# Two written-out norms of a four-layer graph network, applied by GpSimd instead of ScalarE

### What does this kernel compute?

```python
def _layernorm(x, axis=-1, eps=1e-05):
    m = jnp.mean(x, axis=axis, keepdims=True)
    v = jnp.var(x, axis=axis, keepdims=True)
    return (x - m) / jnp.sqrt(v + eps)

x = _layernorm(x + _L0_gnn_ref(x, adj, L0_gnn_W), axis=-1)
x = _layernorm(x + _L1_gnn_ref(x, adj, ...), axis=-1)
x = _layernorm(x + _L2_gnn_ref(x, adj, nodemask, ...), axis=-1)
x = _layernorm(x + _L3_gnn_ref(x, adj, ...), axis=-1)
return x
```

### Which lines change?

The two norms are applied by GpSimd, as (x - mean) * root with both as columns, behind the inverse roots of the stage and ahead of the residual add of layer 0. ScalarE's two instructions, VectorE's `nb` and its semaphore are gone. The first norm's result, the output's and their semaphores keep their places for those that wait for them.

```diff
@@ gpsimd, behind the inverse root of stage s - 1 @@
+                if (g := at(s, NORM0)) is not None:
+                    t = col(g + STAT[0])
+                    pool.wait_ge(rstd_done, g + STAT[0] + 1)
+                    gp.tensor_scalar(x[:, g, :], x[:, g, :], mv[:, ROW[0], t, 0:1], rstd[:, ROW[0], t:t + 1],
+                                     ALU.subtract, ALU.mult).then_inc(norm0_done, 1)
+                if (g := at(s, OUT)) is not None:
+                    t = col(g + STAT[3])
+                    pool.wait_ge(rstd_done, g + STAT[3] + 1)
+                    gp.tensor_scalar(x[:, g, :], x[:, g, :], mv[:, ROW[3], t, 0:1], rstd[:, ROW[3], t:t + 1],
+                                     ALU.subtract, ALU.mult).then_inc(out_done, 1)
@@ scalar @@
-                if (g := at(s, OUT)) is not None:
-                    t = col(g + STAT[3])
-                    act.wait_ge(nb_done, g + STAT[3] + 1)
-                    sc.activation(x[:, g, :], x[:, g, :], ACT.Identity, bias=nb[:, 0, t:t + 1],
-                                  scale=rstd[:, ROW[3], t:t + 1]).then_inc(out_done, 1)
-                if (g := at(s, MIX1)) is not None:
...
-                if (g := at(s, NORM0)) is not None:
-                    t = col(g + STAT[0])
-                    act.wait_ge(nb_done, g + STAT[0] + 1)
-                    sc.activation(x[:, g, :], x[:, g, :], ACT.Identity, bias=nb[:, 1, t:t + 1],
-                                  scale=rstd[:, ROW[0], t:t + 1]).then_inc(norm0_done, 1)
@@ vector @@
-                if 0 <= s - 1 < G + STAT3:
-
-                    t = col(s - 1)
-                    dve.wait_ge(rstd_done, s)
-                    v.scalar_tensor_tensor(out=nb[:, :, t], in0=mv[:, 3:5, t, 0], scalar=-1.0, in1=rstd[:, 3:5, t],
-                                           op0=ALU.mult, op1=ALU.mult).then_inc(nb_done, 1)
```

More of the change, by code:

```diff
@@ L204, in gnn_stack @@
         rstd = sb("rstd", [P, 5, NT])
-        nb = sb("nb", [P, 2, NT])
         bank = [ctx.enter_context(nc.psum_tensor(f"bank{i}", [P, 512], F32)) for i in range(8)]
@@ L317, in gnn_stack @@
         rstd_done = sem("rstd_done")
-        nb_done = sem("nb_done")
         out_done = sem("out_done")
```

### What did one profiled run look like?

The page is one execution under the profiler, slowest core; times in us unless marked ns, Lnnn a source line. Parts: engine busy times, 40 slices in busy tenths (PEclk is TensorE's granted clock), DMA queues, the critical chain, the costliest instruction groups (busy, mean ns, idle before and its releaser), DMA issues.

```text
span 592.8 us, 14345 instructions
## 1 busy us (share of the span) xinstructions
PE 560.8 (95%) x4150; PEld 411.6 (69%) x4150; DVE 498.6 (84%) x2246; ACT 432.4 (73%) x1163; POOL 288.9 (49%) x412
## 2 busy tenths in 40 slices
PE   4799999999999999999999999999999999999873
PEld 1356667777777777777777777777777777777652
DVE  3968788898898889988988888889888898888774
ACT  3367777767877787777777877777778777777644
POOL 1446555544554455445544554455445544554423
PEclk9999999999999999999999999999999999999997
DMA  8620202020210212121111212121000000000012
GB/s 331 264 90 1 91 1 91 1 91 2 70 33 24 74 54 72 55 72 55 30 43 55 73 55 71 55 72 34 22 19 19 20 19 20 20 19 20 19 37 89
DMA packets 16972, 33.85 MB, mean 57 GB/s; under 512 B 1536, under 2 KB 9984, under 8 KB 16768
## 3 DMA queue, kind: packets, MB, share of 16 engines
q1 hardware_dynamic: 16752, 32.41, 16.5%
q10 hardware_dynamic: 144, 0.52, 0.3%
HBM read 24.54 MB, written 8.39 MB: 56 GB/s over the span
## 4 chain that ended last, share of the span: by engine, by line
PE 89%; DVE 5%; ACT 2%; issue 2%; DMA 1%; POOL 1%; POOLq 0%; DVEq 0%; ACTq 0%
PE bank L775 61%; PE bank L860 5%; PE bank L845 4%; PE bank L901 4%; PE bank L833 3%; PE bank L819 3%; PE bank L799 2%; PE bank L810 2%; PE bank L825 2%; PE bank L794 1%; DVE x L562 1%; DMA x<-in_w 1%; PE bank L898 1%; POOL x L415 0%; DVE bst L548 0%
## 5 line engine op out<-in xcount | busy, mean ns | idle before, releaser
L775 PE MATMUL bank<-w_hi,xt 128*128 128x256 f16 (+3 forms) x1792 | 397.6, 297 | 15.9 <-DVE xt L644 9.2
L775 PE MATMUL bank<-w_lo,xt 128*128 128x256 f16 (+3 forms) x896 | 263.1, 297 | 0.0
L775 PEld LDWEIGHTS bank<-w_hi,xt 128*128 128x128 f16 x1792 | 173.9, 100 | 81.6 <-issue 12.5
L415 POOL TENSOR_TENSOR x<-x,s 128x256 f32<-128x256 f32 x64 | 46.6, 729 | 191.7 <-ACT s L501 191.7
L775 PEld LDWEIGHTS bank<-w_lo,xt 128*128 128x128 f16 x896 | 88.0, 98 | 42.1 <-issue 1.4
L548 DVE BATCH_NORM_STATS2 bst<-x 128x6 f32<-128x256 f32 x256 | 106.2, 415 | 2.7 <-POOL x L415 1.7
L409 POOL TENSOR_TENSOR rstd<-veps,minus_half 128x4 f32<-128x4 f32 x78 | 80.8, 1036 | 23.6 <-DVE veps L741 16.9
L501 ACT ACTIVATE s<-s 128x256 f32<-128x256 f32 x64 | 26.7, 417 | 71.9 <-DVE s L665 71.9
L562 DVE SCALAR_TENSOR_TENSOR x<-bank,pcol,x 128x256 f32<-128x256 f32 x128 | 60.8, 479 | 6.1 <-PE bank L775 0.3
L481 ACT ACTIVATE s<-bank 128x512 f32<-128x512 f32 x64 | 38.2, 597 | 32.0 <-PE bank L775 31.9
L418 POOL TENSOR_TENSOR nat<-x,nat 128x256 f16<-128x256 f32 x64 | 42.9, 671 | 37.3 <-ACT nat L523 37.3
(11 more groups left out here) (107 smaller groups left out, 1078.3 us busy)
## 6 DMA issues: line engine op xcount, KB each, us to landing
x<-in_x SPq DMA_DIRECT2D x16, 512.0 KB, 4.7
out_x<-x SPq DMA_DIRECT2D x32, 256.0 KB, 2.3
xt_f<-in_x_t SPq DMA_DIRECT2D x15, 512.0 KB, 4.3
adj<-in_adj_t SPq DMA_DIRECT2D x16, 256.0 KB, 4.4
adj<-in_w SPq DMA_DIRECT2D x1, 1024.0 KB, 9.3
x<-in_rows SPq DMA_DIRECT2D x1, 768.5 KB, 7.5
x<-in_w ACTq DMA_DIRECT2D x1, 512.0 KB, 4.4
xt_f<-in_x_t SPq DMA_DIRECT2D x2, 256.0 KB, 4.8
```

Of the source, the lines that this page charges most:

```text
L415: gp.tensor_tensor(x[:, g, :], x[:, g, :], s0[:, g % 2, 0:D], ALU.add).then_inc(res_done[0], 1)
L775: m = mm(dst, left(a), right(b), start=first and n == 0, stop=last and n == 2, skip_group_check=True)
```

### How long did it take before?

| | before |
|---|---|
| time, median of 3 runs | 595.55 us (595.01 to 597.35) |
| the profiled execution's own time | 594.73 us |
| its span in the trace | 592.8 us |
| TensorE (PE) busy | 560.8 us, 95% |
| VectorE (DVE) busy | 498.6 us, 84% |
| ScalarE (ACT) busy | 432.4 us, 73% |
| GpSimd (POOL) busy | 288.9 us, 49% |
| granted TensorE clock, mean | 0.994 |

### Did it help?

Run time went up by 1.3%.

| | before | after |
|---|---|---|
| time, median of 6 runs | 595.39 us (594.98 to 597.35) | 603.33 us (601.43 to 605.92) |
| ratio after to before, 95% interval | | 1.0131 [1.0101, 1.0162] |
| profiled execution's own time, span | 594.73 us, 592.8 us | 601.45 us, 599.4 us |

The changed kernel is slower by 7.9 us, and its runs lie further apart than those of before: three took 601.43 to 601.96 us and three 604.69 to 605.92 us, and the median falls between the two groups. The profiled execution is of the shorter group; there is no trace of one near 605 us. What the trace shows is therefore a loss of 6.6 us, by the spans.

What follows compares the result with a forecast made beforehand. The prediction took TensorE to bound the kernel where the change acts. Steady stages 0, the end +1.2 us and about 1.2 us given back in filling and draining gave 595.5 us, range 592.8 to 598.3.

Steps and rivals of the forecast that it cites:

- The steady stages cost nothing: Steady stages: both norms fit into GpSimd's 2.93 us idle time ahead of the residual add, so stage length keeps; term 0.
- The price of a norm: GpSimd's two 128x256 passes: 1.0 to 1.2 us a stage for both, from a tensor_scalar row of 473 to 602 ns.
- The end: Behind the last inverse root: five output norms on GpSimd, about 2.5 us in place of 0.84; end put at +1.2 us.
- The 1.2 us given back in filling and draining: Filling and draining stages: a lighter ScalarE and VectorE give back about 1.2 us, an estimate without a row proving it.
- the first norm is ready sooner than ScalarE made it: In a stage, GpSimd's first norm behind the inverse root is ready earlier than ScalarE's was; no size given.
- The way to slower that was named: GpSimd norms with two column operands cost 1 us each and slow VectorE; tail grows 4 us, 600 us; slower 0.12.

### Why was the prediction wrong?

The prediction was 595.5 us, in 592.8 to 598.3; the time was 603.33 us, 7.9 us more than before. The main cause is the end of the program: with the output norm alone on GpSimd the kernel took 601.39 us against 595.20 for the kernel before on the same chip, 6.2 us of the loss. There five output norms stand behind the last inverse root in GpSimd's queue and take 6.03 us, where a shift and one ScalarE norm took 0.84; and the last root starts 1.4 us later than before, because output norms stand between it and the roots ahead of it. With both norms on GpSimd and only the last 8 of 64 output norms put back on ScalarE the kernel took 597.15 us, 6.0 us less of a loss; with the output norm four stages earlier, so that one instead of five follows the last root, the kernel took 597.35 us. The rest goes with layer 1's norm, the first written-out one: alone on GpSimd it made the kernel 1.35 us longer.

**The steady stages cost nothing: right.** The prediction put them at zero, since TensorE is busy without a gap and GpSimd idled 2.93 us ahead of the residual add. After, TensorE is still busy for all 50 us between 300 and 350 us, and GpSimd, busy 74% instead of 49%, still has 0.89 us to spare there. From 102 to 500 us, over 48 graphs, the kernel before needs 397.7 us and the changed one 397.6. A stage lasts 8.5 us by that, not the 7 us of the prediction, which only left GpSimd more room.

**The price of a norm: wrong, and this is the step that failed.** The prediction took about 0.5 us for one pass, by the nearest row: a tensor_scalar of the same size on GpSimd, 473 to 602 ns. That row adds; the norm subtracts. The norm took 1.22 us. With a constant in place of the inverse root it still took 1.15 us, but with an addition in place of the subtraction the output's norm took 0.56 us, and the whole kernel (with layer 1's norm, the first of the two, an addition too, its root left out) 596.56 us, inside the predicted range. The row was of the right engine, size and instruction, and still not of the same form: the operation inside was another.

The Trainium skill's page "GPSIMD Engine Reference", section 4.1 "Engine selection", calls GpSimd's one-input elementwise passes roughly line-rate and its two-input passes about twice as slow as VectorE's. The trace does not bear this out for the subtraction: it has one input tile and took 1.15 to 1.22 us, longer than GpSimd's two-input adds of the same size (722 to 726 ns). Here the measurement decides.

**The end: right in kind, mis-sized.** The prediction counted five norms behind the last root in place of a shift and one norm, gave them 2.5 us and put the end at +1.2 us; they took 6.03 us, and the stretch behind layer 1's last second-hop product (a matmul of every graph; the last started at 553.2 us before and at 552.5 after) grew by 7.3 us. It also expected the roots ahead of them to come sooner, since the variance no longer stands behind the shift. The last variance was indeed ready 0.1 us earlier, but GpSimd, with 1.03 us of root and 1.22 us of norm per graph, had become the slower one, and its root started 1.4 us later. With the addition the five took 2.70 us and that stretch grew by 3.1 us. So the price accounts for 4.2 us of the 7.3, and even at the price assumed the end was put too low, mainly because the last root, expected sooner, still started 0.8 us after its variance, behind a norm and a root, and not 0.1 us after it as before.

**The 1.2 us given back in filling and draining: right for a part of the filling, wrong for the rest.** From layer 1's first second-hop product to 102 us the changed kernel is 0.9 us quicker, 66.2 us instead of 67.1. In the two kernels that moved one norm each, and kept VectorE's shift and the other norm on ScalarE, this took 67.1 and 67.2 us, so the gain comes with the shift gone or with both norms off ScalarE; no run separates the two. In the draining nothing came back: of the lead of 0.7 us all but 0.1 was lost ahead of the last variance, where the granted clock was 0.63 from 580 to 584 us instead of 1.00.

The start of the filling went the other way too. The prediction said that the first norm is ready sooner than ScalarE made it. That holds in a steady stage (1.2 us after the root instead of 1.4), not while the pipeline fills: there the first graph's norm stands behind the second graph's root, which waits for VectorE. With layer 1's norm alone on GpSimd, TensorE's transpose waited 1.1 us for it and layer 1 began 2.1 us late; that kernel took 596.59 us against 595.24. Of its lag 1.4 us are there when the transpose starts; the rest comes over the next product, whose matmuls still took 0.63 us each, where before they went from 0.63 to 0.38 us halfway. The granted clock reads 1.00 from 25 to 30 us in both traces, so why they differ is not shown. In the changed kernel's trace the transpose waited 2.2 us and started 1.0 us late, but these matmuls took 0.38 us from the first on, and layer 1 began only 0.2 us late.

**The way to slower that was named**, norms that cost 1 us each for their two column operands and slow VectorE beside them, with about 600 us, came near in size but not in cause. The second column is worth 0.07 us of 1.22, and VectorE's statistics over 128x256 took 415 ns on average before and after. Slower by over 0.5% had a chance of 0.12.

**What stays open.** The changed kernel's six runs fall into a group of 601.43 to 601.96 us, to which the trace and the 6.6 us above belong, and one of 604.69 to 605.92 us. Those with the output norm alone on GpSimd reach only from 601.31 to 601.56 us in four runs, so the scatter goes with layer 1's norm. A lower clock does not explain the longer runs: their mean granted clock was 0.983 to 0.990, that of the shorter ones 0.980 to 0.982. The lag in the filling is the likely reason: layer 1's second-hop product began at 35.3 us in the one changed execution with a trace, and at 37.0 to 37.2 us in three of the five traced variants with this norm on GpSimd. That an execution near 605 us is such a one was not seen in a trace.

### What carries over to other kernels?

Price an instruction by a row with the same engine, size and operands, and also the same arithmetic operation; on GpSimd the operation alone changed the time of a tensor_scalar by a factor of 2.2 to 2.4. (Adding a negated mean would give the same norm in the cheaper form; no run tried it.) When work moves to an engine that is idle on average, look at the last stages separately: with a software pipeline's lag, as many passes as the lag has stages (here 19 - 14 = 5) stand behind the last thing that this engine makes, and each one counts in full. A slack that is read in the steady stages does not hold while the pipeline fills, where an in-order queue puts the first graph's work behind the second graph's.

### What did the runs show of the hardware?

GpSimd's tensor_scalar on 128x256 f32 with a column operand took 480 ns as add and multiply by a constant, 557 ns as add and multiply by a second column, 1150 ns as subtract and multiply by a constant, and 1219 ns as subtract and multiply by a second column (medians of 64 each). The cost of the subtraction was the same with VectorE idle: the last five of the changed kernel took 6.03 us, 1.21 us each, at the very end, where nothing else computes. Not every subtraction is dear: GpSimd's subtraction of one 128x256 tile from another, with a half-precision result, took 0.67 us, less than its additions of two such f32 tiles (722 to 726 ns).
